# A Mixture of Experts on one core: plain scatters into two token buffers in place of adding scatters into one

### What is the reference?

```python
N, E, K = 4096, 8, 2
capacity = int(N * 1.5 / E)                      # 768 slots for each expert
probs = softmax(x @ router_w + router_b)
topv, topi = top_k(probs, K); topv = topv / topv.sum(-1, keepdims=True)
prio = where(topi.reshape(-1)[None] == arange(E)[:, None], topv.reshape(-1)[None], -1.0)
pv, pp = top_k(prio, capacity)                   # each expert takes its 768 best tokens
tok, w = where(pv > 0, pp // K, 0), where(pv > 0, pv, 0)
h = gelu(einsum('ecd,edh->ech', x[tok], w1) + b1)
out_e = (einsum('ech,eho->eco', h, w2) + b2) * w[..., None]
out = zeros((N, 128)).at[tok.reshape(-1)].add(out_e.reshape(-1, 128))
out = layernorm(out) * ln_g + ln_b
x = x + gb * out
```

### Which lines change?

A token's two experts are told apart by number. The routing step now writes each weight with a sign, plus for the lower expert of the token and minus for the higher. When an expert's rows are done, VectorE takes the absolute value as weight and adds an offset to the row's index where the sign is minus, so that the row goes to a second buffer. No two rows then meet, so scatters are plain writes, and no scatter waits for the expert before. The second buffer is cleared as well, read back as well, and added to the first on VectorE before the final norm. The reads of the first buffer wait for all experts but the last, which is never a token's lower one.

```diff
@@ -57,6 +57,8 @@
 ROW = D + NE
 BASE = T
 NROWS = BASE + NTOK + CAP
+SECOND = NTOK + CAP
+AROWS = NROWS + SECOND
 BITS = 30
 ROUNDS = BITS // 2
 RADIX = 3
...
@@ -201,7 +205,9 @@
         cnt = late(SB)
         tails = late(SB, 2)
         slot_row = late(SB)
+        wsigned = late(2, SB)
         wsel = late(NE * SB)
+        second = late(2, SB)
         idx_in = late(2, SB, dt=I32)
         idx_add = late(2, SB, dt=I32)
         idx = late(NE * SB, dt=I32)
...
@@ -351,19 +357,19 @@
             acc_z = acc_scr.rearrange("(n p) f -> p n f", p=P)
             h2_z = h2_scr[BASE + NTOK:, :].rearrange("(n p) f -> p n f", p=P)
 
-            def clear_sums(first, end):
+            def clear_sums(half, first, end):
                 for n in range(first, end, 4):
-                    m = min(4, end - n)
-                    sp.dma_start(acc_z[:, n:n + m, :], zero[:, 0:m * D].rearrange("p (n f) -> p n f", n=m))\
+                    at = (BASE + half * SECOND) // P + n
+                    sp.dma_start(acc_z[:, at:at + 4, :], zero[:, 0:4 * D].rearrange("p (n f) -> p n f", n=4))\
                         .then_inc(s["scratch_zero"], 16)
 
-            clear_sums(0, 20)
+            clear_sums(0, 0, NTOK // P)
             for k in range(2):
                 write_parts(1, 1, k)
             max_out(0, 0)
             max_rows(0, 0, 0)
             fill(1, 1, 0, None)
-            clear_sums(20, NROWS // P)
+            clear_sums(1, 0, NTOK // P)
             sp.dma_start(h2_scr[0:BASE, :].rearrange("(n p) f -> p n f", p=P), zero[:, 0:QT * ROW].rearrange("p (n f) -> p n f", n=QT))\
                 .then_inc(s["scratch_zero"], 16)
             for n in range(0, SB, 3):
@@ -394,20 +400,26 @@
             load_expert(1, 1)
             write_h2(8)
 
-            sp.wait_ge(s["w_sb"], 2)
+            sp.wait_ge(s["w_signed"], 2)
             for k in range(2):
                 sp.dma_start(h2_scr[BASE:BASE + NTOK, D:ROW].rearrange("(c k p) e -> k p c e", k=2, p=P)[k],
-                             W[:, P * k:P * k + P].rearrange("p (c e) -> p c e", e=NE)).then_inc(s["w_out"], 16)
+                             Ws[:, P * k:P * k + P].rearrange("p (c e) -> p c e", e=NE)).then_inc(s["w_out"], 16)
             with sp.Fori(0, 3) as it:
                 for par in range(2):
                     wait("y_ps", 4 * it + 2 * par + 2)
                     load_expert(2 * it + par + 2, par)
 
-            sp.wait_ge(s["added"], 16 * SB * NE)
-            acc_rows = acc_scr[BASE:BASE + NTOK, :].rearrange("(b a p) f -> p b a f", a=QT, p=P)
+            sp.wait_ge(s["added0"], 16 * SB * (NE // 2))
+            sp.wait_ge(s["added1"], 16 * SB * (NE // 2 - 1))
+            acc_rows, acc2_rows = [acc_scr[BASE + n * SECOND:BASE + n * SECOND + NTOK, :].rearrange("(b a p) f -> p b a f", a=QT, p=P)
+                                   for n in range(2)]
             for b in range(NB):
                 step = [b < end for _, end in LAST].index(True)
                 sp.dma_start(ACC[:, b].rearrange("p (a f) -> p a f", a=QT), acc_rows[:, b]).then_inc(s[f"acc_in{step}"], 16)
+            sp.wait_ge(s["added1"], 16 * SB * (NE // 2))
+            for b in range(NB):
+                step = [b < end for _, end in LAST].index(True)
+                sp.dma_start(ACC2[:, b].rearrange("p (a f) -> p a f", a=QT), acc2_rows[:, b]).then_inc(s[f"acc2_in{step}"], 16)
             for n, b in enumerate(ADDS):
                 sp.wait_ge(s["fadd"], n + 1)
                 sp.dma_start(out_rows[:, b], ACC[:, b].rearrange("p (a f) -> p a f", a=QT)).then_inc(s["out_done"], 16)
@@ -1013,6 +1025,15 @@
             gate(pool.tensor_tensor(gb, magR, lng.unsqueeze(1).to_broadcast(wide), ALU.mult))
             gate(pool.tensor_tensor(gbb, magR, lnb.unsqueeze(1).to_broadcast(wide), ALU.mult))
 
+            for n, (lo, hi) in enumerate(((0, QT * (NB - 1)), (QT * (NB - 1), QT * NB))):
+                wait("signs", n + 1)
+                wide_w = [P, hi - lo, NE]
+                pool.tensor_tensor(rl[:, 5, lo:hi], rl[:, 0, lo:hi], rl[:, 1, lo:hi], ALU.subtract).then_inc(s["twice"], 1)
+                pool.wait_ge(s["twice"], n + 3)
+                signed, r = [v.rearrange("p (c k) e -> p c k e", k=2) for v in (rl[:, 5, lo:hi], rm[:, 6, lo:hi].unsqueeze(2).to_broadcast(wide_w))]
+                Wc = Ws[:, :].rearrange("p (k c e) -> p c k e", k=2, e=NE)[:, lo // 2:hi // 2]
+                pool.tensor_tensor(Wc, signed, r, ALU.mult).then_inc(s["w_signed"], 1)
+
             with pool.Fori(1, SLOTS) as sl:
                 add_bias(sl)
 
@@ -1028,18 +1049,13 @@
                         .then_inc(s[f"gathered{par}"], 16)
 
             def scatter(e, par):
-                wait("y_sb", 2 * e + 1)
-                if not isinstance(e, int) or e > 0:
-                    wait("added", 16 * SB * e)
-                    pool.sem_inc(s["yw_free"], 1)
                 for n in range(SB):
-                    if n == SB // 2:
-                        wait("y_sb", 2 * e + 2)
+                    if n in (0, SB // 2):
+                        wait("y_sb", 2 * e + 1 + n // (SB // 2))
                     rows = bass.IndirectOffsetOnAxis(idx_add[:, par, n:n + 1].bitcast(U32), 0)
-                    pool.indirect_dma_start(acc_scr, rows, yw[:, par, P * n:P * n + P], None, bounds_check=NROWS - 1,
-                                            oob_is_err=True, compute_op=ALU.add).then_inc(s["added"], 16)
-
-            pool.sem_inc(s["yw_free"], 2)
+                    pool.indirect_dma_start(acc_scr, rows, yw[:, par, P * n:P * n + P], None, bounds_check=AROWS - 1, oob_is_err=True)\
+                        .then_inc(s[f"added{par}"], 16)
+
             pool.wait_ge(s["scratch_zero"], 16 * NSCRATCH)
             pool.wait_ge(s["h2_out"], 16 * (SLOTS + 1))
             pool.wait_ge(s["w_out"], 32)
@@ -1190,25 +1206,25 @@
 
             def choose(n, lo, hi):
 
-                c = Chain("route_steps", 16 * n)
+                c = Chain("route_steps", 17 * n)
                 wide = [P, hi - lo, NE]
                 first_logits = logits[:, 2:, :].rearrange("p b (a e) -> p (b a) e", e=NE)[:, lo:hi]
                 R = [rl[:, k, lo:hi] for k in range(6)]
-                M = [rm[:, k, lo:hi] for k in range(6)]
+                M = [rm[:, k, lo:hi] for k in range(8)]
 
                 def over(m):
                     return m.unsqueeze(2).to_broadcast(wide)
 
                 first = cf["first"].unsqueeze(1).to_broadcast(wide)
                 dve.wait_ge(s["lg_sb"], SLOTS + n + 1)
-                for lg, top, hot in ((first_logits, M[0], R[2]), (R[3], M[2], R[4])):
+                for lg, top, hot, at in ((first_logits, M[0], R[2], M[6]), (R[3], M[2], R[4], M[7])):
                     c.link(dve.tensor_reduce(top, lg, axis=AX_X, op=ALU.max))
                     if hot is R[4]:
                         dve.tensor_tensor(M[3], M[2], M[0], ALU.subtract).then_inc(s["top_diff"], 1)
                     c.link(dve.tensor_tensor(R[0], lg, over(top), ALU.is_equal))
                     c.link(dve.tensor_tensor(R[1], R[0], first, ALU.mult))
-                    c.link(dve.tensor_reduce(M[1], R[1], axis=AX_X, op=ALU.max))
-                    c.link(dve.tensor_tensor(hot, R[1], over(M[1]), ALU.is_equal))
+                    c.link(dve.tensor_reduce(at, R[1], axis=AX_X, op=ALU.max))
+                    c.link(dve.tensor_tensor(hot, R[1], over(at), ALU.is_equal))
                     if hot is R[2]:
                         c.link(dve.scalar_tensor_tensor(R[3], hot, NEG, lg, ALU.mult, ALU.add))
                 dve.wait_ge(s["e2_sb"], n + 1)
@@ -1220,6 +1236,8 @@
                 Wc = W[:, :].rearrange("p (k c e) -> p c k e", k=2, e=NE)[:, lo // 2:hi // 2]
                 dve.tensor_tensor(Wc, R[0].rearrange("p (c k) e -> p c k e", k=2), R[1].rearrange("p (c k) e -> p c k e", k=2), ALU.add)\
                    .then_inc(s["w_sb"], 1)
+                c.link(dve.tensor_tensor(M[6], M[6], M[7], ALU.is_gt))
+                dve.tensor_scalar(M[6], M[6], 2.0, -1.0, ALU.mult, ALU.add).then_inc(s["signs"], 1)
 
             def clear(ap, value=0.0):
                 dve.memset(ap, value).then_inc(s["cleared"], 1)
@@ -1399,14 +1417,20 @@
             def take_weights(e, par):
                 dve.wait_ge(s[f"gathered{par}"], 8 * SB * (e - par) + 16 * SB)
                 dve.nop(nofuse=True)
-                dve.tensor_copy(wsel[:, bass.ds(SB * e, SB)], xin[:, par, :, bass.ds(D + e, 1)].rearrange("p n o -> p (n o)"))\
+                dve.tensor_copy(wsigned[:, par, :], xin[:, par, :, bass.ds(D + e, 1)].rearrange("p n o -> p (n o)"))\
                    .then_inc(s["wsel_sb"], 1)
 
             def result(e, par):
-                dve.wait_ge(s["yw_free"], e + 1)
+                if not isinstance(e, int) or e > 1:
+                    dve.wait_ge(s[f"added{par}"], 8 * SB * (e - par))
+                dve.wait_ge(s["wsel_sb"], e + 1)
                 dve.nop(nofuse=True)
```

(28 more changed lines are left out.)

### What does the profiler show before the change?

The page is one execution under the profiler, slowest core; times in us unless marked ns, Lnnn a source line. Parts: engine busy times, 40 slices in busy tenths (PEclk is TensorE's granted clock), DMA queues, the critical chain, the costliest instruction groups (busy, mean ns, idle before and its releaser), DMA issues.

```text
span 738.3 us, 12924 instructions
## 1 busy us (share of the span) xinstructions
PE 513.6 (70%) x3745; PEld 308.4 (42%) x3745; DVE 455.3 (62%) x1211; ACT 285.9 (39%) x509; POOL 412.0 (56%) x512
## 2 busy tenths in 40 slices
PE   1648798998999979999899972300249878867200
PEld 1214355555555545545455431100126656656200
DVE  6669567877788877796767114577755544411147
ACT  1421545664665746666565740000003322222013
POOL 4480265374664746647555451590065888887744
PEclk9969989998999999999999995555559988898755
DMA  7076614425144251442510105000012344443354
GB/s 204 16 185 163 177 18 100 111 45 149 20 89 122 44 131 37 89 122 44 147 22 13 27 17 132 15 7 0 0 42 59 70 72 69 69 71 35 29 125 115
DMA packets 66973, 55.38 MB, mean 75 GB/s; under 512 B 13924, under 2 KB 61028, under 8 KB 66596
## 3 DMA queue, kind: packets, MB, share of 16 engines
q1 hardware_dynamic: 58472, 48.17, 25.9%
q0 software_dynamic: 8448, 6.49, 6.7%
HBM read 30.02 MB, written 24.62 MB: 74 GB/s over the span
## 4 chain that ended last, share of the span: by engine, by line
PE 45%; DVE 15%; issue 13%; POOL 11%; DMA 8%; SPq 4%; ACT 3%; DVEq 1%; POOLq 0%; ACTq 0%
PE S L511 9%; PE S L465 8%; PE S L486 8%; POOL acc_scr L1039 6%; PE S L520 5%; PE S L440 4%; PE S L467 3%; DVE rope L1345 2%; DVE nmx L1162 2%; POOL PT L1027 2%; DMA acc_scr<-PT,Qt 2%; PE S L678 1%; ACT PT L742 1%; DMA Kt<-qk_scr 1%; PE S L542 1%
## 5 line engine op out<-in xcount | busy, mean ns | idle before, releaser
L1162 DVE TENSOR_REDUCE nmx<-S 128x1 f32<-128x512 f32 (+3 forms) x352 | 205.8, 632 | 74.4 <-PE S L467 72.0
L742 ACT ACTIVATE PT<-S 128x512 f32<-128x512 f32 x320 | 169.1, 599 | 67.1 <-PE S L486 67.0
L908 POOL TENSOR_SCALAR_AFFINE_SELECT PT<-PT 128x256 f32<-128x256 f32 x256 | 94.9, 407 | 127.5 <-ACT PT L742 127.5
L465 PE MATMUL S<-Kt,Qt 96*128 96x512 bf16 (+3 forms) x512 | 129.3, 313 | 25.1 <-DVE nmx L1162 11.8
L486 PE MATMUL S<-Qt,Kt 98*128 98x512 bf16 (+3 forms) x512 | 95.3, 306 | 13.6 <-issue 7.0
L467 PE MATMUL S<-causal,identb 128*128 128x128 bf16 x512 | 99.9, 226 | 0.0
L1039 POOL DMA_INDIRECT acc_scr<-PT,Qt x48 | 76.1, 1585 | 19.2 <-issue 13.7
L1027 POOL DMA_INDIRECT PT<-h_scr,Qt x48 | 51.3, 1069 | 57.8 <-issue 51.0
L511 PE MATMUL S<-PT,V 128*32 128x512 f32 (+3 forms) x1056 | 80.2, 445 | 3.0 <-POOL PT L908 3.0
L465 PEld LDWEIGHTS S<-Kt,Qt 96*128 96x128 bf16 x512 | 51.4, 101 | 69.6 <-DVE nmx L1162 27.0
L486 PEld LDWEIGHTS S<-Qt,Kt 98*128 98x128 bf16 x512 | 43.4, 100 | 50.6 <-ACT PT L742 16.1
(11 more groups left out here) (177 smaller groups left out, 696.4 us busy)
## 6 DMA issues: line engine op xcount, KB each, us to landing
qk_scr<-parts SPq DMA_DIRECT2D x32, 192.0 KB, 2.8
Qt<-qk_scr SPq DMA_DIRECT2D x32, 192.0 KB, 3.2
Kt<-qk_scr SPq DMA_DIRECT2D x32, 192.0 KB, 3.6
qk_scr<-parts SPq DMA_DIRECT2D x32, 128.0 KB, 2.8
V<-in_w SPq DMA_DIRECT2D x16, 256.0 KB, 3.2
acc_scr<-RB SPq DMA_DIRECT2D x10, 256.0 KB, 3.6
RB<-rden_scr SPq DMA_DIRECT2D x36, 64.0 KB
h_scr<-h SPq DMA_DIRECT2D x9, 256.0 KB, 3.7
```

The source lines that it names most:

```text
L465: pe.matmul(bank[:, e * w:e * w + w], Qt[0:TROWS, par, g % 2, g // 2, P * qt:P * qt + P], Kt[0:TROWS, par, g // 2, 0:w], start=True, stop= ...
L742: act.activation(o, bank if k < 2 else bank.rearrange("p (h n) -> p h n", h=2), ACT.Exp, scale=SCALE)\
L908: pool.affine_select(out=blocks, in_=blocks, compare_op=ALU.is_ge, fill=0.0, base=0, pattern=[[0, 2], [1, P]], channel_multiplier=-1).then ...
L1162: dve.tensor_reduce(nmx[:, hf, qt, o + 1 - heads:o + 1], S[:, EXP_BANKS + n % MAX_BANKS, 0:heads * w].rearrange("p (e n) -> p e n", e=head ...
```

### How fast was the old version?

| | |
|---|---|
| profiled execution, span | 738.3 us |
| median of the timed runs | 734.91 us |
| busy, whole span: PE, DVE, ACT, POOL | 70%, 62%, 39%, 56% |
| expert stage, 609 to 628 us: PE, DVE, ACT, POOL busy | 15.14, 8.13, 4.41, 15.34 of 19.00 us |
| granted TensorE clock in that stretch | 0.86 of full |
| scatter, from issue to landing, median | 3.3 us |
| eight reads of the sums | issued 706.25 to 711.89 us |
| GpSimd idle before the first gather (537.75 us) | 37.59 us |
| first five clears of the sums, 256 KB each, on SyncE's queue | 52.68 to 55.90 us, parts writes from 56.00 us |

### What was predicted before the run?

GpSimd's gathers and adding scatters were taken to set the expert stage's pace. Saving 28 us on the path to the final reads less 8 us of added work gave 20 us, so 714.5 us, range 705 to 729.

### Did it help?

The edit saved 2.6% of the run time.

The changed kernel takes 717.10 us (median of 4 runs, 715.22 to 718.15) where the kernel before took 734.89 us: ratio 0.9741, 95% interval 0.9712 to 0.9769. The prediction was 714.5 us, range 705 to 729. Measured again later the kernel took 718.94 us beside 738.40 us for the kernel before, ratio 0.9752 (0.9719 to 0.9784), so 17.8 and 19.5 us less in two comparisons.

A forecast was written before the change was run, and what follows sets the result against it.

The forecast's parts named there:

- A plain scatter costs what a gather does, so an expert costs 15.8 us of GpSimd in place of 19.1: Expert stage, GpSimd: plain scatter 1.32 us with its gap, like a gather; twelve transfers take 15.8 us, as much as TensorE.
- TensorE's last product comes 18 us earlier: End of expert stage: about six periods shrink by 3 us each, so TensorE's last down product ends near 670, not 688 us.
- After the last product 7 us in place of 17 to the last reads: After TensorE's last product: only three scatters and a 3.3 us landing remain, about 7 us in place of 17.
- 28 us off the path: Path to the final reads: shorter expert periods and the dropped wait for the expert before together save 28 us.
- 8 us come back: Added costs: tail additions about 5 us, five more clears about 2 us, two routing steps below 1 us.
- The tail: After the last reads start: eight 128x512 additions on VectorE at 0.68 us each, about 5 us; second reads replace today's.
- The five more clears: Clears of 256 KB each, three ahead of parts writes that follow without a gap: about 2 us.
- the routing term: Routing stage: the two new steps cost below 1 us.
- The rival, that a plain scatter costs 1.56 us as well and the kernel ends near 738 us: Expert stage: issuing 128 rows sets the time, periods stay 19.1 us, 8 us are added; slower given 0.06.

### Why was the prediction right?

The kernel went from 734.89 to 717.10 us, and 714.5 us was predicted. The main cause: GpSimd makes an indirect plain scatter of 128 rows in 0.98 us and an adding one in 1.56 us, and GpSimd's issues set the pace of the expert stage. With plain scatters alone put into the kernel before (one buffer, all waits kept, each token's earlier expert lost) it took 709.26 us in place of 738.36; with the adding form alone put back into the changed kernel it took 742.62 us in place of 718.94.

- **A plain scatter costs what a gather does, so an expert costs 15.8 us of GpSimd in place of 19.1.** Right. Most plain scatters take 0.98 us against 1.56 for an adding one, most gathers 1.01. In the waiting part of the stage experts now follow each other every 15.8 to 16.1 us, before every 19.4 to 19.8.
- **TensorE's last product comes 18 us earlier.** Right: counted from the first gather it ends after 132.4 us in place of 150.1, so 17.7 us (672.22 in place of 687.89 us from the start, as the first gather came 2 us later). The 18 us had been put together as six periods of 3 us. The timeline has four that shrank by 3.4 to 3.8 us and one by 2.5, so a period too many and a gain too small for each cancelled out, which is luck. The same step said that TensorE would then need as long as GpSimd; that was off. With the clock granted at its full 2.4 GHz level and no wait, TensorE takes 13.7 us for an expert, and it still waits 0.9 to 2.8 us for gathered rows. The 15.8 us read from the kernel before held work at a granted clock of 0.83 to 0.86.
- **After the last product 7 us in place of 17 to the last reads.** Right in size, wrong in detail: 8.05 us in place of 18.36 (the 17 was misread by 1 us from 687.89 and 706.25 us). Not three scatters but five were issued after the product's end at 672.22 us, from 672.84 to 677.99 us, and the reads started 2.28 us after the last one, not 3.3. With adding scatters and no waits this gap is 14.6 us, so 3.7 us of the gain are the waits. With plain scatters the waits are almost free: the kernel before with plain scatters keeps them and needs 8.6 us.
- **28 us off the path.** Right: from the first gather to the last reads 140.5 us in place of 168.5. The split was wrong in one point: the prediction let the end of the waits between experts count towards the gain, and with plain scatters those waits cost next to nothing.
- **8 us come back.** Right in sum within 2 us, wrong in each of its terms. The whole cost of the second buffer is 718.94 - 709.26 = 9.7 us (two chips, on which the kernel before took 738.40 and 738.36 us; good to some 3 us). The tail was put at 5 us and costs 3.0 (715.92 us without second reads and additions, 718.94 with): most likely a part of the eight additions fills gaps in which VectorE used to wait for reads (1.25 and 0.46 us ahead of the second and third group of blocks before, 0.18 us and none after). The five more clears were put at 2 us: eight fewer clears brought 715.92 down to 710.30 us, so five are worth about 3.5 us (5/8 of 5.6, an estimate), and in the traces the first write of the softmax sums comes 2.9 us later with five more clears. The routing steps were put below 1 us and cost 2.8 to 2.9 us.
- **Where the routing term failed.** The steps were put below 1 us with no row behind it, which fits VectorE's other operations of their size (0.15 to 0.19 us in the trace). The second of the two new ones, a TENSOR_SCALAR on 128x4 numbers, ran beside a GpSimd TENSOR_TENSOR on 128x1024 and took 2.20 us, ending 0.02 us after it. With the sign moved to GpSimd the stretch from the logits to the first gather went from 66.3 to 63.85 us (63.48 before the change). The Trainium skill, in "SBUF — State Buffer", section "Who interferes with whom", says that VectorE and GpSimd share a pair of SBUF ports under an exclusive lock, that `tensor_scalar` can contend for it when its operands meet certain conditions, and that the loser "fully blocks". With that rule the trace agrees in this step, which ended with GpSimd's instruction. It doesn't in another: a TENSOR_SCALAR of the same shape took 0.17 us 1.4 us earlier, while GpSimd was in a TENSOR_SCALAR on 128x1024 of 3.68 us. The same pair of rows, 2.20 and 0.17 us, stands in the traces of four other runs with this routing code. So what is shown is the stall beside GpSimd's TENSOR_TENSOR and its price of 2.5 us; the lock as its cause is not.
- **The rival, that a plain scatter costs 1.56 us as well and the kernel ends near 738 us.** It did not happen. With the adding form put back the scatters take 1.56 us again and the kernel behaves as that rival has it: 742.62 beside 738.36 us, 4.3 us slower by medians where the sum had 3.

Not settled: whether GpSimd's 0.58 us for the adding form is the time to write more descriptors or something else in it. The packets (8448 against 3072, 112 more for each adding scatter, and the same bytes) point to the first, but no run separated them. Also open are 2.7 of the 5.2 us gained by moving the sign: they lie between the first gather and the last reads, where two executions of the changed kernel differ by 1.5 us.

### What carries over to other kernels?

When GpSimd issues indirect transfers back to back, read the duration of each form in the timeline and multiply: 0.58 us for each of 48 adding scatters, 28 us in all, was the price here, and a buffer for each possible writer of a row bought it back for 9.7 us. The waits between experts were worth 3.7 us with adding scatters and about 0.5 us with plain ones (8.6 against 8.05 us from the last product to the reads), so try the cheaper transfer before the lifting of waits. Before adding a small VectorE step, look at what GpSimd does beside it: here one beside its TENSOR_TENSOR on 128x1024 took 2.20 us, and moving the work to GpSimd itself, behind that operation, took the stall away. Zeroing one more scratch buffer is not free when it stands in the queue that feeds the first stage, even though that stage lies some 500 us ahead of its use.

### What did the runs show of the hardware that was not expected?

- An adding scatter makes 144 packets by the counts of the profile's page if a gather and a plain scatter make 32 each (48 x 32 + 48 x 144 = 8448; 96 x 32 = 3072, an equal share assumed), for the same 6.49 MB. Its median time from issue to landing was 3.3 us, the plain one's 2.3 us.
- Plain scatters are sometimes 1.49 us long. In the changed kernel one at 575.49 us ran while VectorE worked on 128x768 numbers (L1396); two more, of 1.49 us at 589.38 and of 1.54 us at 603.19 us, also began while that VectorE line was running (from 589.00 and 602.80 us, 1.02 us each). No run tested whether the one causes the other:

```profile
574.08 1.11 POOL L1056 DMA_INDIRECT acc_scr<-PT,Qt  x1 [0.30 <-issue]
575.49 1.49 POOL L1056 DMA_INDIRECT acc_scr<-PT,Qt  x1 [0.30 <-issue]
577.29 0.98 POOL L1056 DMA_INDIRECT acc_scr<-PT,Qt  x1 [0.30 <-issue]
...
575.11 1.02 DVE L1396 SCALAR_TENSOR_TENSOR PT<-Qt,PT 128x768 bf16<-128x768 f32 x1
```

- TensorE's granted clock in the expert stage rose from 0.83 to 0.86 of full in the stretches of the kernel before (590 to 647 us) to 1.00 in three of the four periods of the changed kernel between 588.4 and 652.4 us and 0.89 in the other; its idle time ahead of the turns had been 3.7 to 4.9 us and was 0.9 to 2.8 us in the first three of these. TensorE waited for gathered rows in these periods and did not set the pace, so little of the gain is taken to be due to the clock; no run held it fixed.
